# Two adaLN blocks with a selective scan and a mixture of experts: taps and first replicas spread by TensorE, nine activation slots, new orders

**Profiler page.** One profiled execution on the slowest core, in us unless ns is written; L12 is line 12 of the kernel. 1 busy time (PEld: TensorE's weight loads), 2 busy tenths in 40 slices (PEclk: granted clock), 3 DMA queues, 4 the chain that ended last, 5 costly groups with the idle time before them and its releaser, 6 DMA issues.

```text
span 254.2 us, 5274 instructions; the slowest of 8 cores (252.3 to 254.2 us)
## 1 busy us (share of the span) xinstructions
PE 212.3 (84%) x1528; PEld 162.3 (64%) x1528; DVE 203.3 (80%) x503; ACT 213.2 (84%) x572; POOL 184.4 (73%) x183
## 2 busy tenths in 40 slices
PE   7589589884878778868888879978898899889996
PEld 7468458561755558746588658866674656657666
DVE  3264659999999999999998887868488976999741
ACT  2257798999999998999989996999979988987461
POOL 6037699999999999999999999662539614955000
PEclk9999959998599999999999999999999999999999
DMA  5774940485787113820130029200270017320101
GB/s 105 217 183 160 265 113 3 93 200 153 181 203 187 62 41 61 274 60 5 33 73 0 0 68 205 48 0 0 34 219 1 1 48 199 94 52 4 44 0 31
DMA packets 20813, 23.65 MB, mean 93 GB/s; under 512 B 2440, under 2 KB 18352, under 8 KB 20656
## 3 DMA queue, kind: packets, MB, share of 16 engines
q1 hardware_dynamic: 20784, 23.31, 35.7%
HBM read 10.00 MB, written 0.72 MB: 42 GB/s over the span
## 4 chain that ended last, share of the span: by engine, by line
ACT 39%; PE 18%; issue 12%; POOL 11%; DMA 10%; DVE 6%; SPq 2%; ACTq 0%; DVEq 0%; POOLq 0%
POOL sums L881 7%; ACT da0g L1051 4%; ACT da L1051 4%; ACT L924 4%; PE mm L1749 4%; PE mm L1758 4%; ACT da0g L1071 3%; DVE h L1305 3%; POOL u L863 3%; DMA sums<-in_spread 3%; DMA dt_rep<-dt 2%; ACT hw L1107 2%; ACT xn L970 2%; ACT b_rep L1071 2%; PE mm L1664 2%
## 5 line engine op out<-in xcount | busy, mean ns | idle before, releaser
L881 POOL TENSOR_TENSOR sums<-h,c_rep 128x512 f32<-128x512 f32 x64 | 80.1, 1278 | 0.4 <-DVE h L1305 0.3
L863 POOL TENSOR_TENSOR u<-b_sb,dtx_rep 128x512 f32<-128x512 f32 x32 | 40.6, 1282 | 2.9 <-DMA dtx_rep<-dtx 2.7
L1305 DVE TENSOR_TENSOR_SCAN h<-da0g,carry,u 128x256 f32<-128x256 f32 x48 | 33.5, 732 | 1.5 <-issue 0.6
L1305 DVE TENSOR_TENSOR_SCAN h<-da,carry,u 128x256 f32<-128x256 f32 x48 | 33.4, 731 | 0.6 <-POOL sums L881 0.3
L1051 ACT ACTIVATE da<-dt_rep,pack_mix 128x256 f32<-128x256 f32 x64 | 29.3, 500 | 2.7 <-DMA dt_rep<-dt 2.7
L906 POOL TENSOR_TENSOR u<-rep 128x256 f32<-128x256 f32 (+1 forms) x24 | 21.8, 923 | 11.5 <-DVE sums L1322 6.6
L1051 ACT ACTIVATE da0g<-dt_rep,pack_mix 128x256 f32<-128x256 f32 x64 | 28.2, 466 | 0.8 <-DVE h L1305 0.4
L906 POOL TENSOR_TENSOR u<-dtx_rep,dt_rep 128x512 f32<-128x512 f32 x16 | 20.4, 1303 | 8.0 <-DVE sums L1322 5.7
L1285 DVE TENSOR_TENSOR u<-dtx_rep,b_rep 128x512 f32<-128x512 f32 x32 | 21.9, 686 | 3.1 <-DMA dtx_rep<-dtx 2.0
L1649 PE MATMUL mm<-hB,pack_moe 128*128 128x256 f32 x80 | 20.9, 391 | 2.5 <-DVE hw L1353 1.0
L1675 PE MATMUL mm<-hw,ident 128*128 128x128 f32 x144 | 19.6, 282 | 3.2 <-ACT hw L1107 2.0
(11 more groups left out here) (173 smaller groups left out, 512.1 us busy)
## 6 DMA issues: line engine op xcount, KB each, us to landing
dt_rep<-dt SPq DMA_DIRECT2D x32, 128.0 KB, 2.8
dtx_rep<-dtx SPq DMA_DIRECT2D x32, 128.0 KB, 2.9
c_rep<-rows SPq DMA_DIRECT2D x4, 512.0 KB, 4.3
dt_rep<-ddx SPq DMA_DIRECT2D x16, 128.0 KB, 2.7
pack_moe<-in_moe SPq DMA_DIRECT2D x1, 1216.0 KB, 8.5
b_sb<-rows SPq DMA_DIRECT2D x4, 256.0 KB, 3.9
rep<-ddx SPq DMA_DIRECT2D x16, 64.0 KB, 2.1
dtx_rep<-rows SPq DMA_DIRECT2D x2, 512.0 KB, 4.5
```

Source lines behind the costliest of these rows:

```text
L863: pool.tensor_tensor(u1[:, p % UP, :, 0:n], by_two(b_sb[:, c % 2, 0:2 * n], n), dtx_rep[:, c % 2, n * k:n * k + n].unsqueeze(1).to_broadca ...
L881: pool.tensor_tensor(sums0[:, by, p % SP0, :, 0:n], h[:, by, p % HP, :, 0:n], v, ALU.mult).then_inc(s_hc[by], 1)
L1305: ins = dve.tensor_tensor_scan(h[:, by, p % HP, i, 0:n], decay, step, carry0[:, by, ring, i:i + 1] if c else 0.0, ALU.mult, ALU.add)
```

**Old kernel.**

| what | before |
|---|---|
| time, median of 3 executions | 262.11 us (261.02 to 268.75) |
| the profiled execution's own time | 255.99 us |
| its span on the slowest core | 254.2 us |
| granted clock of the cores, mean | 0.966 to 0.980 |
| busy: PE, DVE, ACT, POOL | 212.3, 203.3, 213.2, 184.4 us |
| POOL busy from 120 to 150 us | 29.64 of 30 us |
| POOL busy from 150 to 240 us | 51.4 of 90 us |
| table loads of ScalarE at L924 | 15, 1283 ns each |

**Computes.**

```
h = layernorm(x) * (1 + ca) + sa
x = x + ga * scan0(h)                 # block 0
h = layernorm(x) * (1 + cb) + sb
x = x + gb * experts0(h)
...                                   # block 1 has the same frame

def scan0(h):                         # 256 inner channels, 16 states, 4 taps
    xc, z = split(h @ W_in)
    xc = silu(conv1d_causal(xc, conv_w) + conv_b)
    dt_raw, B, C = split(xc @ W_x)    # 1, 16, 16 columns
    dt = softplus(dt_raw @ W_dt + b_dt)
    for each t:                       # one state row per channel and state
        s = exp(dt * A) * s + dt * xc * B
        y = sum over states of s * C
    return ((y + D_param * xc) * silu(z)) @ W_out

def experts0(h):                      # 8 experts, top 2, and a shared one
    routed = sum over experts of combine * (silu(h @ w1[e]) @ w2[e])
    shared = sigmoid(h @ gate) * ((silu(g) * up) @ down)
    return routed + shared
```

**Change tried.** The broadcast of the taps is replaced by a DMA of one row (4 KB) to partition 0 and two matmuls with a row of ones; VectorE multiplies the weights by the taps out of the two banks. The twelve matmuls of `warm_up` are gone. For the first two channel groups of the first chunk, TensorE spreads `dt` and `dt * xc` with selection matrices that ScalarE makes from the identity: ScalarE reads the spread `dt` from its bank for its first VectorE-side exponentials, and VectorE copies the spread `dt * xc` to `dtx_rep`. The GpSimd-side exponentials still read `dt_rep`, which DMAs fill as before. The activations of experts have nine slots instead of two pairs. All orders, banks and counts of extra matmuls are new: `blk1` is now the last of the loads at the start instead of the 64th DMA task, and `fold_blk1` is GpSimd's task 14, between `dtx0` of the first chunk and the first `u0`, instead of its task 104.

```diff
-WARM = 12
+REP = 2
...
         "load": (order of "first", "x", "conv0", "mix0", "rows", "x_rest", "mods", "low", "blk1", "moe0")
-        "load": (0, 1, 2, 6, 4, 5, 3, 7, 63, 8),
+        "load": (2, 1, 0, 7, 3, 5, 4, 6, 9, 8),
...
-        "diag_d": (5,), "fold_out0": (8,), "fold_moe0": (13,), "w_conv1": (79,), "fold_blk1": (104,),
+        "diag_d": (6,), "fold_out0": (11,), "fold_moe0": (12,), "w_conv1": (74,), "fold_blk1": (14,),
-        "dtx0": (12, 29, 44, 69),
+        "dtx0": (13, 31, 54, 67),
...
-KEEP_WARM = (0, 5, 0, 0, 0, 0, 0, 3, 0, 0, 0, 0, 0, 5, 0, 0, 5, 0, 5, 5, 1, 7, 0, 0, 3, ...
+KEEP_WARM = (1, 0, 0, 0, 1, 0, 0, 0, 0, 0, 0, 0, 0, 0, 0, 0, 10, 0, 0, 0, 0, 0, 12, 2, 0, 0, 2, 3, 3, 2, 3, ...
...
-        h_act = sb("h_act", [P, 2, 2, CW])
+        h_act = sb("h_act", [P, NE + 1, CW])
-        conv0_bc = of_setup(TAPS0 * DI)
+        taps0 = of_setup(TAPS0 * DI)[0:1, :]
...
-                    sp.dma_start(conv0_bc, w["spread"][0:n0].partition_broadcast(P)).then_inc(s_spread, 16)
+                    sp.dma_start(taps0, w["spread"][0:n0].unsqueeze(0)).then_inc(s_taps, 16)
...
                 elif name == "x_rest":
-                    sp.wait_ge(s_spread, 16)
+                    sp.wait_ge(s_first, 16)
...
+            def sel_step_():
+                act.wait_ge(s_const, N_CONST0)
+                act.copy(sel_step[:].rearrange("p k (r a) -> p (k r) a", a=SLO),
+                         ident[:, 0:REP * R].unsqueeze(2).to_broadcast([P, REP * R, SLO])).then_inc(s_rep, 1)
...
                     c, k, n = p // PC0, p % PC0, E0[p // PC0]
-                    if i == 0:
+                    early = by == VEC and p < REP
+                    if early and i == 0:
+                        act.wait_ge(s_rep, 2)
+                    elif i == 0:
                         act.wait_ge(s_dtrep[c % 2][k // KPH][k % KPH // KPP], done(c, KPP))
...
-                    ins = act.activation(da[:, i, 0:n], dt_rep[:, c % 2, n * k:n * k + n], ACT.Exp, scale=a0[:, k, s:s + 1])
+                    step = bank_of("rep_dt")[:, CW * k:CW * k + n] if early else dt_rep[:, c % 2, n * k:n * k + n]
+                    ins = act.activation(da[:, i, 0:n], step, ACT.Exp, scale=a0[:, k, s:s + 1])
...
-                wait(act, s_sec0, 5 * c + j - 1 if j >= 2 else 5 * c + (j and -1))
+                wait(act, s_sec0, 5 * c + j - 4 if c else 0)
                 if j < 4:
-                    act.activation(h_act[:, j % 2, :, 0:E0[c]], v, ACT.Silu).then_inc(s_h1a, 1)
+                    act.activation(h_act[:, 2 * j:2 * j + 2, 0:E0[c]], v, ACT.Silu).then_inc(s_h1a, 1)
...
-            def w_conv0_():
+            def w_conv0_(half):
+                two = slice(2 * half, 2 * half + 2)
                 dve.wait_ge(s_first, 16)
-                dve.wait_ge(s_spread, 16)
-                for k in range(TAPS0):
-                    ins = dve.tensor_tensor(w_conv0[:, k, :], part("w_x_in0"), conv0_bc[:, DI * k:DI * k + DI], ALU.mult)
-                ins.then_inc(s_conv0, 1)
+                dve.wait_ge(s_taps, 17 + half)
+                dve.tensor_tensor(w_conv0[:, two, :], bank_of("taps_" + "ab"[half]).rearrange("p (k d) -> p k d", k=2),
+                                  part("w_x_in0").unsqueeze(1).to_broadcast([P, 2, DI]), ALU.mult).then_inc(s_conv0, 1)
...
+            def dtx_copy():
+                n = E0[0]
+                dve.wait_ge(s_rep, 3)
+                dve.tensor_copy(dtx_rep[:, 0, 0:REP * n].rearrange("p (k t) -> p k t", k=REP),
+                                by_two(bank_of("rep_dtx"), n)).then_inc(s_dtxrep[0][0][0], 16 * REP)
...
-            def warm_up():
-
+            def taps(half):
                 pe.wait_ge(s_const, N_CONST0)
-                for _ in range(WARM):
-                    pe.matmul(u[:, 0, 0, 0:P], ident[:], ident[:], start=True, stop=True)
+                v = claim("taps_" + "ab"[half])
+                pe.wait_ge(s_taps, 16)
+                pe.wait_ge(s_fill, 2)
+                pe.matmul(v[:, 0:BANK], ones[0:1, 0:P], taps0[:, BANK * half:BANK * half + BANK], start=True, stop=True
+                          ).then_inc(s_taps, 1)
...
+            def replicated(v, src):
+
+                for k in range(REP):
+                    ins = pe.matmul(v[:, CW * k:CW * k + E0[0]], sel_step[:, k, :],
+                                    src[:, 0, 0, 0:E0[0]], start=True, stop=True)
+                ins.then_inc(s_rep, 1)
+
+            def rep_dt():
+                v = claim("rep_dt")
+                pe.wait_ge(s_rep, 1)
+                pe.wait_ge(s_dt0, 1)
+                replicated(v, dt)
+
+            def rep_dtx():
+                v = claim("rep_dtx")
+                pe.wait_ge(s_dtx0, 1)
+                replicated(v, dtx)
```

More of the change, by code:

```diff
@@ L112, in tasks @@
     put("pool", "constants", "constants_rest", "diag_d", "fold_out0", "fold_moe0", "w_conv1", "fold_blk1")
-    put("act", "silu_c", "neg_a", "low_rank")
-    put("pe", "warm_up", "mods_a", "mods_b", "gate_rows", "low_rank")
-    put("dve", "fills", "w_conv0", "mods_a", "mods_b", "gates")
+    put("act", "sel_step", "silu_c", "neg_a", "low_rank")
+    put("pe", "taps_a", "taps_b", "mods_a", "mods_b", "gate_rows", "low_rank")
+    put("dve", "fills", "w_conv0_a", "w_conv0_b", "mods_a", "mods_b", "gates")
     for pos in range(4):
@@ L127, in tasks @@
     each("sp", "rows0 b0 c0", N0)
-    each("sp", "dt_rep0 dtx_rep0", N0, H0, KPH)
+    each("sp", "dt_rep0", N0, H0, KPH)
+    for n in list(np.ndindex(N0, H0, KPH))[REP:]:
+        order["sp"].append(("dtx_rep0", tuple(int(k) for k in n)))
     each("pe", "spread_b", N0)
+    put("pe", "rep_dt", "rep_dtx")
+    put("dve", "dtx_copy")
     each("dve", "product", NP0)
@@ L171 @@
     "sp": {
-        "load": (0, 1, 2, 6, 4, 5, 3, 7, 63, 8),
[9 rows of a table removed]
[L182 to L186, removed]
+        "load": (2, 1, 0, 7, 3, 5, 4, 6, 9, 8),
[9 rows of a table added]
+        "store": (125, 136, 135, 137, 138),
+        "dt_rep1": (83, 84, 89, 100, 94, 95, 96, 97, 104, 107, 109, 111, 114, 116, 120, 121, 131, 132, 126,
+            134),
+        "dtx_rep1": (90, 91, 88, 93, 98, 99, 101, 102, 112, 113, 105, 106, 117, 118, 123, 124, 128, 129,
+            122, 133),
     },
@@ L189 @@
         "constants": (0,),
[L190 to L197, removed]
-        "dtx0": (12, 29, 44, 69),
[L199 to L206, removed]
+        "constants_rest": (3,),
+        "diag_d": (6,),
+        "fold_out0": (11,),
+        "fold_moe0": (12,),
+        "w_conv1": (74,),
+        "fold_blk1": (14,),
+        "rstd": (1, 4, 7, 9),
+        "shift": (2, 5, 8, 10),
+        "dtx0": (13, 31, 54, 67),
+        "u0": (15, 16, 17, 20, 25, 26, 34, 35, 40, 41, 42, 45, 50, 53, 59, 60, 65, 66, 68, 69, 76, 80, 81,
+            85, 86, 92, 93, 94, 98, 105, 106, 107),
+        "hcv": (18, 19, 23, 24, 29, 30, 32, 37, 43, 44, 48, 49, 55, 56, 61, 62, 72, 73, 77, 78, 82, 87, 90,
+            91, 96, 97, 102, 103, 109, 111, 116, 117),
+        "hcg": (21, 22, 27, 28, 33, 36, 38, 39, 46, 47, 51, 52, 57, 58, 63, 64, 70, 71, 75, 79, 83, 84, 88,
+            89, 95, 99, 100, 104, 108, 110, 112, 120),
+        "dtx1": (101, 113, 129, 142, 143),
+        "u1": (114, 115, 118, 119, 121, 122, 123, 124, 125, 126, 127, 128, 130, 131, 132, 133, 134, 135,
             136, 137, 138, 139, 140, 141, 144, 145, 146, 147, 148, 149, 150, 151, 152, 153, 154, 155, 156,
@@ L210 @@
     "act": {
+        "sel_step": (5,),
         "silu_c": (0,),
[L212 to L218, removed]
[14 rows of a table removed]
@@ L233 @@
[L233 to L239, removed]
[7 rows of a table removed]
-        "scale": (340, 384, 391, 407, 408, 426, 428, 431),
-        "softexp0": (7, 45, 70, 129),
-        "softln0": (8, 46, 71, 134),
@@ L250 @@
-        "ex": (102, 167, 238, 287, 305, 361, 385, 420, 429),
-        "softexp1": (194, 234, 300, 350, 359),
-        "softln1": (197, 237, 302, 353, 360),
+        "neg_a": (8,),
+        "low_rank": (22,),
+        "norm": (1, 6, 23, 24, 90, 151, 215, 279, 173, 228, 290, 334, 295, 356, 386, 415, 426),
+        "hT": (2, 11, 30, 51, 92, 155, 218, 284, 177, 231, 293, 337, 298, 359, 390, 419, 427),
+        "ln_var": (87, 144, 206, 275, 168, 222, 283, 328, 287, 346, 373, 411, 423),
+        "rstd": (88, 145, 207, 276, 169, 224, 286, 330, 289, 350, 383, 412, 424),
@@ new lines @@
+        "shift": (89, 149, 213, 278, 171, 226, 288, 331, 291, 355, 384, 413, 425),
[14 rows of a table added]
+        "silu_h": (106, 107, 138, 139, 140, 165, 166, 182, 201, 202, 244, 245, 246, 247, 248, 294, 297, 307,
+            308, 310),
+        "scale0": (128, 154, 158, 200, 212, 214, 252, 267, 274, 309, 317, 320),
+        "xz1": (183, 234, 296, 342, 343),
+        "abs1": (184, 237, 301, 344, 357),
+        "xdbl1": (197, 238, 302, 348, 370),
+        "cmat": (223, 239, 299, 387, 410),
[7 rows of a table added]
+        "scale": (354, 376, 377, 404, 420, 428, 430, 432),
@@ L253 @@
+        "softexp0": (9, 46, 79, 130),
```

(106 more changed lines are left out.)

**After the run.** New time over old: 1.0112, so slower.

The kernel after took 260.47 us (median of 21 executions, 259.02 to 266.9), the kernel before 261.77 us (median of 21, 255.98 to 268.75). By the medians the change gains 1.3 us, where 257.5 us had been predicted. The comparison by the fastest executions of each kernel gives a ratio of 1.0112, with a 95% interval of 1.0065 to 1.0159, within 2% but on the slow side, because it leans on the only two of the 21 executions of before that were under 260 us (255.98 and 259.05), while after had none under 259.02 us.

The account below looks back on a forecast made before the run. Bounds: a serial chain at the start, then GpSimd, hardly pausing from 28.34 to about 145 us. Terms 2.7 + 1 + 1.5 - 1 were taken as some 4 to 5 us, giving 257.5 us, range 252.5 to 262.0.

Parts of the forecast that it names:

- the taps: At the start, a one-row load replaces the 7.29 us broadcast; first-chunk matmuls start near 9.3 instead of 12.02 us, saving 2.7 us.
- the replicas: Early in the first chunk, spreading by TensorE removes 2.99 us of DMA; 1 us counted, as GpSimd still waits over DRAM.
- a fold moved on GpSimd: Block 1's weight fold moves from 139 to 143 us into GpSimd's idle time near the start; 1.5 us counted.
- a cold TensorE: At the start, without warm-up matmuls, TensorE may run at a lower clock; 1 us loss counted.
- The granted 0.57: Clock reading on TensorE after two idle microseconds, taken as the sign that idling lowers the clock; behind the 1 us loss.
- the new orders behind GpSimd's last product: The new order was said to have as many table loads as the old, so nothing was counted for it.

**Why the prediction was wrong.**

I had forecast 257.5 us, 4.6 us under the 262.11 us of before, made up of 2.7 us from the taps, 1 us from the replicas, 1.5 us from a fold moved on GpSimd, and 1 us given back to a cold TensorE; these terms add up to 4.2 us. The measured median was 260.47 us, 1.3 us under before's 261.77 us, and the comparison put the kernel at 1.1% slower (interval 0.7% to 1.6%). The range of 252.5 to 262.0 us held the median; the size of the gain did not hold, and in the comparison the direction did not either.

**The main cause: a third clock level that eats the gain.** In all 21 executions of the kernel after, at least one pair of cores had a mean granted clock of TensorE under 0.9; in the profiled one the trace shows why: six cores were granted 0.81 from about 31 to 190 us. Medians over the cores at a mean clock under 0.9 and over 0.95 (called free below):

| kernel | cores under 0.9 | free cores | what it costs |
|---|---|---|---|
| before (13 executions) | 258.9 us | 253.2 us | 5.7 us |
| after (21 executions) | 257.2 us | 249.2 us | 8.0 us |
| new code, old orders (10) | 260.2 us | 254.7 us | 5.5 us |

Seven more executions of before, on another chip, gave 258.95 and 253.7 us. A free core gained 4.0 us by the change, a core at the level only 1.7 us, and the time is that of the slowest core. The proof that it is the clock: with zeros for all inputs and not an instruction changed no core showed the level, and the times were 258.35 us for before and 253.18 us for after, where with each core's own data they are 261.8 and 260.5 us. In the kernel after the zeros changed nothing else that the spans show (a median core span of 249.1 us with zeros, 249.2 us on free cores with data). In the kernel before they did something else too, as its cores took 254.9 us with zeros and 253.2 us free with data, so the 5.2 us between the two runs with zeros is at the high end of what the change is worth at a free clock. Its low end is 2.5 us, between the fastest single execution of before (255.98 us) and the median of after with zeros on every other core (253.49 us).

The kernel after pays more for the level, 8.0 us against 5.7 us. The traces tell where, but not why. From the start of GpSimd's last product of block 0 to the end, the six cores at 0.81 of after needed 95.8 us on the mean and its two free cores 91.6 us. With the old orders on the new code the same stretch took 98.2 us with all cores at 0.81, and on the free cores of before 96.8 us. So the stretch in which the new orders win is the one that the level lengthens. On the six cores at 0.81 of after TensorE is busy 91 to 92% of the span and holds 37 to 43% of the chain of waits, against 15 to 17% on its two free cores. But with the old orders at the level it is busy 90 to 91% and holds 39 to 53%, so these shares do not show that the new orders leave it less slack.

Six of the 21 executions of after took 261.61 to 266.90 us. In each of them some cores had a mean clock of 0.82 to 0.84, where most cores at the level have 0.87 to 0.88; no trace of such an execution was kept.

**The step that failed first: the baseline.** I read the path from the one profiled execution of before, at 255.99 us with all cores at 0.966 or more, and forecast for a metric whose median was 262.11 us. Those 6 us should have been asked about. The table of times showed it (its own time and the median differ by 2.4%), and I took the profile as typical. In 20 later executions of before, every one had cores at 0.85 to 0.88 and took 260.83 to 262.53 us.

The Trainium skill, "TensorE: Matmul & The Clock Gate", section "Part 1: The HAM clock gate", under "Seeing it yourself", has this level: a peak-current limit takes a die to 13/16 of the clock once three of its cores run dense matmuls, and zeroed inputs do not trip it. The granted 0.81, the runs with zeros, and the run with own data on two cores of each die, all at 0.973 or more, agree with it. It says that the whole die is taken; here cores 0 and 1 were at 0.875 and 0.879 while cores 2 and 3 of the same die were at 0.986, so the measurement decides, and the level came by pairs.

**The taps, 2.7 us forecast, and about 0.7 us measured at the end of the matmuls.** The earlier start of the first chunk's matmuls, sixteen records in the trace, came for the most part: on the mean of the 8 cores at 9.43 instead of 11.42 us. But they took 5.60 us on the mean instead of 4.32 (3.69 on five cores of before, 5.38 on three), so they ended at 15.03 instead of 15.74 us. I had this in the sum, as a cold TensorE without its warm-up, and put 1 us on it; it took 1.3, and 2.3 us on the core whose rows the forecast used. The granted 0.57 that I had read as what idle time ends at was the mean of a stretch in which the clock fell from 1.00 to 0.50. On the three cores of before that took 5.38 us the clock row shows it, with 0.50 from about 12 us on. In the kernel after the row shows 1.00 all through the start and gives no sign of it, only the durations do: 379 ns a record in the median on core 2 of before, 634 ns on core 2 of after. That the missing warm-up is the cause is likely and not shown: six identity matmuls put back brought 3.72 us on one core of eight and 5.31 to 6.23 us on the others. The start of `silu_c` and `w_conv0` (two operations ahead of these matmuls) also hung on a load that had become third in its queue: it landed at 7.28 us instead of 3.86 on core 2.

**The replicas, 1 us forecast, nothing measured.** The first exponential did come earlier, at 26.03 instead of 26.87 us on core 2. GpSimd's first product did not: 27.85 us on the mean, against 27.67. On six of the eight cores the wait only changed its name, from the DMA of the replicated product to that of `b_sb` over DRAM; on cores 3 and 5 the product followed right behind the moved fold. On core 0 this DMA took 4.68 us from 23.70 us on, and the new order of SyncE had put it behind three replicas. The first scan was at 28.41 us on the mean, against 28.29. All in all the start brought nothing, and the new code with the old orders cost a free core 1.5 us.

**The fold, 1.5 us forecast, about 1 us measured.** Put back alone, with zeros for all inputs, it cost 1.15 us (253.98 to 256.49 us against 251.65 to 253.53 us), or 0.84 us against a run on the same chip with zeros on half the cores. It delayed the start of GpSimd's last product of block 0 by 1.8 us on the mean, and the mean core ended 1.1 us later. What the forecast did not see is that the fold fills the pause ahead of GpSimd's first product. On five cores of 32, in three of four traces with the fold in its new place, GpSimd had no pause left there: a small VectorE operation took 3.98 to 4.61 us instead of 0.17 to 0.92, ended as GpSimd's third product did, and put the first scan at 30.35 to 32.40 us instead of 27.14 to 29.87. In each of these three traces the slowest core was one of the five. With the fold put back no core showed it.

**Not counted at all: the new orders behind GpSimd's last product.** I had written that the orders bring nothing that can be counted. With zeros, the mean core of before needed 97.2 us from the start of the last product of block 0 to the end (157.9 to 255.1 us), that of after 92.3 us (156.9 to 249.2). These 4.9 us are most of the 5.9 us by which the mean core ended earlier. Only part of it is told apart: with the old orders the new code, its nine slots included, gained nothing, so it takes the new orders to gain; which of them was not tried.

So the total of the forecast lies inside what the change is worth at a free clock (2.5 to 5.2 us), but that is luck: two of its terms brought next to nothing, the largest gain was not in it, and the clock is one that the kernel seldom has.

**What to carry to other kernels.**

Compare the time of the profiled execution with the median before reading its path: where they differ by 2%, list every core's clock in many executions and read the path of a core in the common state. When all cores run a program with a dense TensorE, price each matmul stage at the level that they share. A load made smaller gains only what its successors can use: look at the next wait to end on the engine that sets the pace, and at the duration of the first matmuls beside the clock row. Before work is moved into an engine's pause, look at which small operations of its neighbours ran in that pause.

**What was not expected of the hardware.**

- TensorE's clock was granted at 0.81 for some 160 us, on cores 0 and 1, 4 and 5, 6 and 7 together, while cores 2 and 3 were free. It came by pairs, and which pairs changed from execution to execution. In 21 executions of after, 105 cores were under 0.9 and 57 over 0.95, and in one pair alone the two differed: one core read 1.000 beside one at 0.823, yet took as long (263.4 and 262.6 us).
- The same instructions on zeros run at 253.18 us and on data at 260.47 us. Zeros on every other core are enough to free all eight (253.49 us).
- In the kernel after the records show a granted 1.00 from the first microsecond, while the first matmuls take up to twice their later duration. In the run with six identity matmuls put back, two matmuls that use one row of the array (3.78 us) and then four full ones ended that on one core of eight (the next eight matmuls took 3.72 us) and not on the seven others (5.31 to 6.23 us).
- A VectorE operation on 128x3 elements took 3.98 us beside three GpSimd products in a row and ended 0.03 us behind them, where it took 0.17 us on other cores.
